# Gate rows of the first experts: one by TensorE instead of two, the second by a DMA load of its own

## The chip, the cores and the metric

One Trainium2 chip, all 8 of its cores. The metric is the device time of the slowest core in microseconds. Each core runs the same program on its own data and no core waits for another.

## The reference, cut to what matters

One transformer layer on x of 4 sequences x 1024 tokens x 256 channels: linear attention over 16 heads, then a mixture of experts. Each core computes 512 tokens (half a sequence; it reads the other half for the sums over keys).

```python
x = x + attention(layernorm(x))              # q, k softmax, state = k^T v, out = q state, layernorm, Wo
x2 = layernorm(x)
topk_idx, topk_w = router(x2, gate_w, bias_e)        # 4 of 16 experts, by groups of 4; weights sum to 2.5
combine = zeros(T, 16); combine[rows, topk_idx] += topk_w
routed = sum over e of combine[:, e, None] * (relu2(x2 @ up_w[e].T) @ down_w[e].T)
shared = relu2(x2 @ shared_up.T) @ shared_down.T     # relu2(x) = relu(x)**2
out = x + routed + shared
```

Every expert is computed for every token; a gate weight of zero drops what the router did not pick.

## The kernel before, in words

Each operand of a large product is held as two parts, hi and lo, so that a product takes three passes on TensorE (hi x hi, lo weights x hi, hi weights x lo), each over two blocks of 128 channels: a group of 6 matmuls.

The feed-forward part runs over 20 chunks of 128 hidden units: chunks 0 to 3 are the shared part, chunks 4 to 19 are experts 0 to 15 (chunk j = expert j - 4). up(j) (L506) makes the hidden units of chunk j, 128 units x 512 tokens, in one of four PSUM banks. For an expert, VectorE's weigh(j) reads them twice: relu times the gate row of the expert (L1050), then relu times that (L1054), which gives gate * relu(h)^2 in another bank; ScalarE's square(j) copies it to y_hi (L717), VectorE's y_low(j) takes the rest, y_lo (L1061). down(j) (L541) multiplies y by the down weights into two accumulating banks, 5 and 6. The profile names the reused buffers by their first use: e_chan is weigh's first result, xT_hi is y_hi, xT_lo is y_lo.

The order on TensorE is written out by hand: up(0) to up(6), g_turn, g_rows(0), g_rows(1), up(7), down(0) to down(3), then up(8), down(4), up(9), down(5) and so on, with down four chunks behind up; the last two chunks by thirds of the output (down_late, L552). up(j) waits until the bank of chunk j - 4 has been read; down(j) waits for y_hi(j), and ahead of its third pass for y_lo(j). down(0) also waits for as many gate row copies as there are rows by TensorE (g_rows_out, PE_SPREAD), since a row may stand in bank 5 or 6.

The gate row of an expert is needed as 128 partitions x 512 tokens, the same row in every partition. The router ends on VectorE with the weights as tokens x experts (r_root). From there two ways lead to the rows:

- by TensorE: g_rows(e) (L495) spreads the row with four transposing matmuls of 128 tokens (8 instructions in the profile's count for one row, 16 for two), ScalarE's g_rows_copy(e) (L743) copies the bank to its place in one of two slots of four rows (xn for experts 0 to 3 and 8 to 11, e_tok for 4 to 7 and 12 to 15). Experts 0 and 1 go this way.
- by DRAM: g_turn (L487) and g_out (L739) bring the weights to 16 rows of 512 on chip, SyncE writes them to g_dram (L278), waits for that, and loads them back with partition broadcast (g_load, L272): rows 2 and 3 (512 KB), rows 4 to 7, 8 to 11, 12 to 15 (1024 KB each). A load into a slot that is in use waits until the old rows have been used (weighed, L270). weigh waits for the load whose first row it uses.

SyncE's queue in this stage, in order: write g_dram, rows 2 and 3, rows 4 to 7, weight loads f_load(8) and f_load(9) (L261, 512 KB each, for chunks 16 to 19; each waits until POOL's w_lo of the chunks that held its slot is done), rows 8 to 11, rows 12 to 15, the stores of the output.

ScalarE's order there (loop over j at its end): relu of the shared chunks, at j = 2 g_out and g_rows_copy(0), square(2), g_rows_copy(1), and f_split_hi(j + 6), which makes w_hi of the weights six chunks ahead (L686); POOL follows with w_lo (L1158). VectorE's order: y_low(0) to y_low(3), then weigh(4), weigh(5), y_low(4), weigh(6), y_low(5) and so on.

Of the kernel before, what the change touches and what calls it, by code (L numbers as in the profile page):

```python
# [40 lines left out]
ENDS = ((0, slice(0, 512)), (1, slice(0, 256)), (1, slice(256, 512)))  # L41
END_BANK = (0, 3, 4)
LATE = 2
PE_SPREAD = 2
G_LOADS = ((PE_SPREAD, 4), (4, 8), (8, 12), (12, 16))
G_BANK, SPREAD_BANK = 5, (6, 5)


def layer_kernel(nc, x, weights, rows, columns, identity, masks, out):
# [11 lines left out]
    GB = 4  # L61
# [4 lines left out]
    with ExitStack() as ctx:  # L66
# [3 lines left out]
        def sem(name):  # L70
            return ctx.enter_context(nc.semaphore(name))
# [126 lines left out]
        g_rows_full, g_rows_out = sem("g_rows_full"), sem("g_rows_out")  # L198
        g_spread = [sem(f"g_spread{k}") for k in range(len(G_LOADS))]
        weighed = sem("weighed")  # L200
# [17 lines left out]
        def f_lo_done(j):  # L218

            return f_w_lo, j + 1  # L220

        def g_of(e):

            return g_slots[(e // GB) % 2][:, e % GB, :]
# [14 lines left out]
        @block.sync  # L239
        def _(sp):  # L240
            own = x[0:TOK, :].rearrange("(p t) c -> p t c", t=OWN)
            other = x[TOK:SEQ, :].rearrange("(p t) c -> p t c", t=OWN)
            sp.dma_start(x_tok[:, 0:2, :], own[:, 0:2, :]).then_inc(x_in[0], 16)
            sp.dma_start(x_tok[:, 2:4, :], own[:, 2:4, :]).then_inc(x_in[1], 16)
            sp.dma_start(raw_k[:], weights[:, 0:PIECE]).then_inc(k_in, 16)
            sp.dma_start(x_tok[:, 4:6, :], other[:, 0:2, :]).then_inc(x_in[2], 16)
            sp.dma_start(x_tok[:, 6:8, :], other[:, 2:4, :]).then_inc(x_in[3], 16)
            sp.dma_start(raw_q[:], weights[:, PIECE:2 * PIECE]).then_inc(q_in, 16)
            sp.dma_start(col_c[:], columns).then_inc(columns_in, 16)
            sp.dma_start(row_c[:], rows.partition_broadcast(P)).then_inc(rows_in, 16)  # L250
            sp.dma_start(mask_c[:], masks).then_inc(mask_in, 16)
            sp.dma_start(raw_o[:].rearrange("p k c -> p (k c)"), weights[:, 3 * PIECE:4 * PIECE]).then_inc(o_in, 16)
            sp.dma_start(raw_v[:].rearrange("p k c -> p (k c)"), weights[:, 2 * PIECE:3 * PIECE]).then_inc(v_in, 16)

            def f_load(load):
                if load >= SLOTS:

                    for j in range((load - SLOTS) * PER_LOAD, (load - SLOTS + 1) * PER_LOAD):
                        sp.wait_ge(*f_lo_done(j))
                at = (4 + load * PER_LOAD) * PIECE  # L260
                sp.dma_start(raw_f[:, load % SLOTS, :], weights[:, at:at + PER_LOAD * PIECE]).then_inc(  # L261
                    f_in[load % SLOTS], 16)

            def g_load(n):

                lo, hi = G_LOADS[n]
                if n == 0:
                    sp.wait_ge(g_saved, 16)
                if lo >= 2 * GB:

                    sp.wait_ge(weighed, hi - 2 * GB)
                sp.dma_start(g_slots[(lo // GB) % 2][:, lo % GB:lo % GB + hi - lo, :],  # L272
                             g_dram[lo:hi, :].partition_broadcast(P)).then_inc(g_spread[n], 16)

            for load in range(8):
                f_load(load)
            sp.wait_ge(gT_out, 1)
            sp.dma_start(g_dram, g_chan).then_inc(g_saved, 16)  # L278
            for n in range(2):
                g_load(n)  # L280
            f_load(8)
            f_load(9)
            g_load(2)
            g_load(3)
            for n, (c, tokens) in enumerate(ENDS):
                sp.wait_ge(summed, n + 1)
                sp.dma_start(out[c * P:(c + 1) * P, tokens], out_chan[:, c, tokens]).then_inc(stored, 16)
            sp.wait_ge(stored, 16 * len(ENDS))

        @block.tensor  # L290
        def _(pe):
# [190 lines left out]
            def g_turn():  # L482
                pe.wait_ge(weight_done, 1)

                pe.wait_ge(x1T_out, KC)
                for t in range(OWN):
                    mm = pe.transpose(bank[0:E, G_BANK, t * P:(t + 1) * P], r_root[:, t, 0:E], ident)  # L487
                mm.then_inc(gT_full, 1)

            def g_rows(e):  # L490

                if SPREAD_BANK[e] == G_BANK:
                    pe.wait_ge(gT_out, 1)
                for t in range(OWN):
                    mm = pe.matmul(bank[:, SPREAD_BANK[e], t * P:(t + 1) * P],  # L495
                                   r_root[:, t, e:e + 1].broadcast_to([P, P]), ident, start=True, stop=True)
                mm.then_inc(g_rows_full, 1)
# [31 lines left out]
            def down(j):  # L529
                if j == 0:  # L530

                    pe.wait_ge(g_rows_out, PE_SPREAD)
                passes = [(w_hi, y_hi), (w_lo, y_hi), (w_hi, y_lo)]
# [78 lines left out]
            g_turn()  # L612
            for e in range(PE_SPREAD):
                g_rows(e)
# [11 lines left out]
        def _(act):  # L626
# [57 lines left out]
            def f_split_hi(j):  # L684
                act.wait_ge(*f_loaded(j))
                a.activation(w_hi[:, f_columns(j)], f_raw(j), ACT.Copy).then_inc(f_w_hi, 1)  # L686
# [13 lines left out]
            def relu(j):  # L700

                act.wait_ge(hid_full, j + 1)
                a.activation(u[:, j % HB, :], bank[:, HID_BANKS[j % len(HID_BANKS)], :], ACT.Relu).then_inc(
                    relu_done, 1)

            def square(j):
                y = bank[:, Y_BANKS[j % YR], :]
                act.wait_ge(*hid_read(j))
                if j < SHARED:
                    if j >= YR:  # L710

                        act.wait_ge(y_lo_done, j - YR + 1)
                    a.activation(y, u[:, j % HB, :], ACT.Square).then_inc(squared, 1)
                    act.wait_ge(squared, j + 1)
                if j >= HB:
                    act.wait_ge(y_used, j - HB + 1)
                a.activation(y_hi[:, j % HB, :], y, ACT.Copy).then_inc(y_hi_done, 1)  # L717
# [19 lines left out]
            def g_out():  # L737
                act.wait_ge(gT_full, 1)
                a.activation(g_chan, bank[0:E, G_BANK, :], ACT.Copy).then_inc(gT_out, 1)  # L739

            def g_rows_copy(e):
                act.wait_ge(g_rows_full, e + 1)
                a.activation(g_of(e), bank[:, SPREAD_BANK[e], :], ACT.Copy).then_inc(g_rows_out, 1)  # L743
# [60 lines left out]
            for j in range(CH):  # L804

                for ahead in ([0], [1], list(range(2, SHARED)))[j] if j < 3 else []:
                    relu(ahead)
                if j == 2:
                    g_out()
                    g_rows_copy(0)  # L810
                square(j)
                if j == 2:
                    g_rows_copy(1)
                if 2 <= j < CH - AHEAD:
                    f_split_hi(j + AHEAD)

        @block.vector
        def _(dve):
# [218 lines left out]
            def weigh(j):  # L1037

                e = j - SHARED
                dve.wait_ge(hid_full, j + 1)  # L1040

                if j - HB < SHARED:
                    dve.wait_ge(squared, j - HB + 1)
                if e < PE_SPREAD:
                    dve.wait_ge(g_rows_out, e + 1)
                for n, (lo, _) in enumerate(G_LOADS):
                    if e == lo:
                        dve.wait_ge(g_spread[n], 16)
                hid = bank[:, HID_BANKS[j % len(HID_BANKS)], :]
                v.scalar_tensor_tensor(out=u[:, j % HB, :], in0=hid, scalar=0.0, in1=g_of(e), op0=ALU.max,  # L1050
                                       op1=ALU.mult).then_inc(weighed, 1)
                dve.wait_ge(weighed, e + 1)
                dve.wait_ge(y_lo_done, j - YR + 1)
                v.scalar_tensor_tensor(out=bank[:, Y_BANKS[j % YR], :], in0=hid, scalar=0.0, in1=u[:, j % HB, :],  # L1054
                                       op0=ALU.max, op1=ALU.mult).then_inc(rooted, 1)
# [199 lines left out]
```

## Time and profile before

| what | value |
| --- | --- |
| time, median of 3 runs | 110.19 us (109.64 to 110.93) |
| the profiled execution's own time | 110.27 us |
| its span on the slowest core, core 3 | 108.5 us |
| spans of cores 0 to 7 | 107.4, 107.2, 107.4, 108.5, 108.3, 107.9, 108.0, 107.8 us |
| busy: PE, PEld, DVE, ACT, POOL | 102.9, 89.3, 78.0, 52.7, 36.5 us |
| HBM read, written | 11.57 MB, 0.56 MB |

The profile is of one execution, on its slowest core unless a core is named. PE is TensorE's matmul, PEld its weight load (which runs beside it), DVE VectorE, ACT ScalarE, SPq SyncE's DMA issues. All times in it are counted from the start of the span; the execution's own time has 1.8 us beyond the span.

### The profile page before, as it was taken

To read this page: it belongs to the slowest core of one execution; us is meant where nothing else is said; L and a number is where in the kernel's file an instruction comes from. 1 tells how busy PE (TensorE), PEld (TensorE's weight loads), DVE (VectorE), ACT (ScalarE), POOL (GpSimd) and SP (SyncE) were. 2 spreads that over 40 slices of the span, in tenths; PEclk is the share of its full clock that TensorE was granted. 3 is DMA by queue.
4 is the path that set the end of the run, shared out by engine and by line. 5 is a ranking of instruction groups with operands and counts; after the bars stand their busy time and mean duration, and the time that the engine had idled before them with its cause. 6 is when DMAs were issued, how large, how long until landed. Compare 5 with 4: busy or idle time off the path is not lost.

```text
span 108.5 us, 1762 instructions; the slowest of 8 cores (107.2 to 108.5 us)
## 1 busy us (share of the span) xinstructions
PE 102.9 (95%) x606; PEld 89.3 (82%) x606; DVE 78.0 (72%) x204; ACT 52.7 (49%) x115; POOL 36.5 (34%) x35
## 2 busy tenths in 40 slices
PE   6988899999999999999999999999999999999990
PEld 6985689879999899797988788888888888888880
DVE  0459998897946788942687259999977777777481
ACT  4124628769654457645882957456444422222200
POOL 0002471459695400039000084775764400000000
PEclk9999999999999999999999999999999999999999
DMA  2899899500600500003720069979456000000005
GB/s 70 184 258 172 155 320 379 224 0 0 193 3 12 187 0 0 0 0 86 211 95 0 12 116 186 329 218 307 207 121 266 0 0 0 0 6 0 0 0 193
DMA packets 4216, 12.24 MB, mean 113 GB/s; under 512 B 608, under 2 KB 1120, under 8 KB 3824
## 3 DMA queue, kind: packets, MB, share of 16 engines
q1 hardware_dynamic: 4064, 12.06, 38.6%
q8 instruction: 5, 0.08, 0.3%
q10 hardware_dynamic: 144, 0.07, 0.2%
q14 instruction: 3, 0.02, 0.1%
HBM read 11.57 MB, written 0.56 MB: 112 GB/s over the span
## 4 chain that ended last, share of the span: by engine, by line
PE 86%; DMA 5%; DVE 3%; ACT 2%; issue 1%; SPq 0%; DVEq 0%
PE bank L506 27%; PE bank L541 23%; PE bank L384 7%; PE bank L312 5%; DMA x_tok<-x 5%; PE bank L443 3%; PE bank L341 3%; PE bank L552 3%; PE bank L295 2%; PE bank L431 2%; PE bank L495 2%; PE bank L468 1%; PE bank L302 1%; PE bank L376 1%; ACT f_hi L697 1%; PE bank L397 1%
## 5 line engine op out<-in xcount | busy, mean ns | idle before, releaser
L1158 POOL TENSOR_TENSOR w_lo<-raw_f,w_hi 128x512 fp32r<-128x512 f32 x20 | 25.7, 1292 | 34.6 <-ACT w_hi L686 21.9
L717 ACT ACTIVATE xT_hi<-bank 128x512 fp32r<-128x512 f32 x20 | 12.0, 599 | 22.4 <-DVE bank L1054 22.2
L1061 DVE TENSOR_TENSOR xT_lo<-bank,xT_hi 128x512 fp32r<-128x512 f32 x20 | 13.5, 681 | 3.9 <-ACT xT_hi L717 3.8
L506 PE MATMUL bank<-f_hi,w_hi 128*128 128x512 f32 (+1 forms) x48 | 13.5, 363 | 0.5 <-ACT f_hi L697 0.5
L506 PE MATMUL bank<-f_lo,w_hi 128*128 128x512 f32 (+1 forms) x48 | 13.3, 358 | 0.0
L506 PE MATMUL bank<-f_hi,w_lo 128*128 128x512 f32 (+1 forms) x48 | 13.1, 353 | 0.0
L686 ACT ACTIVATE w_hi<-raw_f 128x512 fp32r<-128x512 f32 x20 | 12.3, 626 | 0.0
L295 PE MATMUL bank<-ones_c 128*128 128x128 f32 x70 | 10.5, 311 | 1.4 <-DVE eps_c L1065 1.1
L1054 DVE SCALAR_TENSOR_TENSOR bank<-bank,e_chan 128x512 f32<-128x512 f32 x16 | 11.2, 699 | 0.5
L541 PE MATMUL bank<-xT_hi,w_hi 128*128 128x512 f32 x36 | 11.2, 392 | 0.0
L295 PEld LDWEIGHTS bank<-ones_c 128*128 128x128 f32 x70 | 9.9, 224 | 1.6 <-DVE eps_c L1065 1.1
L541 PE MATMUL bank<-xT_hi,w_lo 128*128 128x512 f32 x36 | 11.1, 390 | 0.0
L541 PE MATMUL bank<-xT_lo,w_hi 128*128 128x512 f32 x36 | 11.1, 389 | 0.0
L506 PEld LDWEIGHTS bank<-f_hi,w_hi 128*128 128x128 f32 x48 | 8.3, 189 | 2.0 <-ACT f_hi L697 0.9
L506 PEld LDWEIGHTS bank<-f_lo,w_hi 128*128 128x128 f32 x48 | 8.5, 188 | 1.7 <-DVE f_lo L980 0.4
L506 PEld LDWEIGHTS bank<-f_hi,w_lo 128*128 128x128 f32 x48 | 8.5, 189 | 1.3
L541 PEld LDWEIGHTS bank<-xT_hi,w_hi 128*128 128x128 f32 x36 | 6.7, 188 | 1.7 <-ACT xn L743 0.4
L384 PE MATMUL bank<-e_tok,xn 128*128 128x128 f32 x64 | 7.7, 277 | 0.2 <-ACT e_tok L675 0.2
L541 PEld LDWEIGHTS bank<-xT_lo,w_hi 128*128 128x128 f32 x36 | 6.8, 188 | 1.4
L541 PEld LDWEIGHTS bank<-xT_hi,w_lo 128*128 128x128 f32 x36 | 6.8, 188 | 1.4
L384 PEld LDWEIGHTS bank<-e_tok,xn 128*128 128x128 f32 x64 | 7.4, 192 | 0.5 <-ACT e_tok L675 0.5
L1050 DVE SCALAR_TENSOR_TENSOR e_chan<-bank,e_tok 128x512 f32<-128x512 f32 x8 | 5.5, 688 | 2.9 <-PE bank L506 2.8
(156 smaller groups left out, 176.3 us busy)
## 6 DMA issues: line engine op xcount, KB each, us to landing
raw_f<-weights SPq DMA_DIRECT2D x10, 512.0 KB, 7.0
e_tok<-g_dram SPq DMA_DIRECT2D x2, 1024.0 KB, 7.8
x_tok<-x SPq DMA_DIRECT2D x4, 256.0 KB, 5.9
xn<-g_dram SPq DMA_DIRECT2D x1, 1024.0 KB, 9.0
xn<-g_dram SPq DMA_DIRECT2D x1, 512.0 KB, 6.3
row_c<-rows SPq DMA_DIRECT2D x1, 392.0 KB, 11.0
raw_k<-weights SPq DMA_DIRECT2D x1, 256.0 KB, 6.3
raw_q<-weights SPq DMA_DIRECT2D x1, 256.0 KB, 7.7
```

The source lines that it names most:

```text
L295: pe.matmul(bank[:, at, 0:P], ones_c[:], ones_c[:], start=True, stop=True)
L312: mm = pe.matmul(bank[:, K_BANK[h][c], :], w[:, at:at + P], a[:, k, h * TOK:(h + 1) * TOK], start=first, stop=last)
L341: mm = pe.matmul(dst, a[:, k, t * P:(t + 1) * P], w[:, w_at + k * C:w_at + (k + 1) * C], start=first and n == 0, stop=n == 3 * KC - 1, ski ...
L384: mm = pe.matmul(bank[:, XE_BANK[c][k], c * P:(c + 1) * P], xn[:, t, k * P:(k + 1) * P], e_tok[:, t, c * P:(c + 1) * P], start=t == 0, sto ...
L506: mm = pe.matmul(bank[:, HID_BANKS[j % len(HID_BANKS)], tokens], w[:, at:at + P], a[:, k, tokens], start=n == 0, stop=n == 3 * KC - 1)
L541: mm = pe.matmul(bank[:, DOWN_BANKS[c], :], w[:, col:col + P], part[:, j % HB, :], start=j == 0 and n == 0, stop=j == CH - LATE - 1 and n ...
L686: a.activation(w_hi[:, f_columns(j)], f_raw(j), ACT.Copy).then_inc(f_w_hi, 1)
L717: a.activation(y_hi[:, j % HB, :], y, ACT.Copy).then_inc(y_hi_done, 1)
L1050: v.scalar_tensor_tensor(out=u[:, j % HB, :], in0=hid, scalar=0.0, in1=g_of(e), op0=ALU.max, op1=ALU.mult).then_inc(weighed, 1)
L1054: v.scalar_tensor_tensor(out=bank[:, Y_BANKS[j % YR], :], in0=hid, scalar=0.0, in1=u[:, j % HB, :], op0=ALU.max, op1=ALU.mult).then_inc(ro ...
L1061: v.tensor_tensor(y_lo[:, j % HB, :], bank[:, Y_BANKS[j % YR], :], y_hi[:, j % HB, :].bitcast(F32), ALU.subtract).then_inc(y_lo_done, 1)
L1158: g.tensor_tensor(w_lo[:, f_columns(j)], f_raw(j), w_hi[:, f_columns(j)].bitcast(F32), ALU.subtract).then_inc(f_w_lo, 1)
```

## The change

TensorE spreads the row of expert 0 only (PE_SPREAD = 1), through bank 6. Row 1 becomes a DMA load of its own, 256 KB, the first after g_dram is written; rows 2 and 3 follow at once. The load of rows 4 to 7 first waits until row 1 has landed. down(0) waits for one gate row copy instead of two, weigh(5) (expert 1) for the semaphore of the new load, and ScalarE's second gate row copy after square(2) is gone.

```diff
--- before.py
+++ after.py
@@ -41,9 +41,9 @@
 ENDS = ((0, slice(0, 512)), (1, slice(0, 256)), (1, slice(256, 512)))
 END_BANK = (0, 3, 4)
 LATE = 2
-PE_SPREAD = 2
-G_LOADS = ((PE_SPREAD, 4), (4, 8), (8, 12), (12, 16))
-G_BANK, SPREAD_BANK = 5, (6, 5)
+PE_SPREAD = 1
+G_LOADS = ((PE_SPREAD, 2), (2, 4), (4, 8), (8, 12), (12, 16))
+G_BANK, SPREAD_BANK = 5, (6,)
 
 
 def layer_kernel(nc, x, weights, rows, columns, identity, masks, out):
@@ -266,6 +266,9 @@
                 lo, hi = G_LOADS[n]
                 if n == 0:
                     sp.wait_ge(g_saved, 16)
+                if lo == GB:
+
+                    sp.wait_ge(g_spread[0], 16)
                 if lo >= 2 * GB:
 
                     sp.wait_ge(weighed, hi - 2 * GB)
@@ -276,12 +279,12 @@
                 f_load(load)
             sp.wait_ge(gT_out, 1)
             sp.dma_start(g_dram, g_chan).then_inc(g_saved, 16)
-            for n in range(2):
+            for n in range(3):
                 g_load(n)
             f_load(8)
             f_load(9)
-            g_load(2)
             g_load(3)
+            g_load(4)
             for n, (c, tokens) in enumerate(ENDS):
                 sp.wait_ge(summed, n + 1)
                 sp.dma_start(out[c * P:(c + 1) * P, tokens], out_chan[:, c, tokens]).then_inc(stored, 16)
@@ -809,8 +812,6 @@
                     g_out()
                     g_rows_copy(0)
                 square(j)
-                if j == 2:
-                    g_rows_copy(1)
                 if 2 <= j < CH - AHEAD:
                     f_split_hi(j + AHEAD)
```

## Rows read from the trace of the kernel before

**Rows 1.** The page, part 4: shares of the chain that ended last, by engine.

```profile
...
PE 86%; DMA 5%; DVE 3%; ACT 2%; issue 1%; SPq 0%; DVEq 0%
...
```

**Rows 2.** Chain of waits in order of time: start us, us, what.

```profile
...
58.70 1.83 PE bank L495 x16
60.53 1.40 PE bank L506 x6
61.93 5.71 PE bank L541 x24
67.64 1.36 PE bank L506 x6
...
```

**Rows 3.** Timeline, 59 to 64 us: start us, us, engine, line, operation [idle before].

```profile
...
59.63 0.60 ACT L743 ACTIVATE xn<-bank 128x512 f32<-128x512 f32 x1 [0.31 <-PE bank L495]
...
60.29 0.71 PE L506 MATMUL bank<-f_hi,w_hi 128*128 128x512 f32 x2
...
60.84 0.62 PE L506 MATMUL bank<-f_hi,w_lo 128*128 128x512 f32 x2
...
61.25 0.59 ACT L743 ACTIVATE xn<-bank 128x512 f32<-128x512 f32 x1
...
61.89 0.30 PEld L541 LDWEIGHTS bank<-xT_hi,w_hi 128*128 128x128 f32 x2 [0.40 <-ACT xn L743]
...
63.38 0.62 PE L541 MATMUL bank<-xT_hi,w_hi 128*128 128x512 f32 x2
...
```

**Rows 4.** Timeline, 65 to 79 us, VectorE and weight loads of down(4), down(7).

```profile
...
65.44 0.68 DVE L1050 SCALAR_TENSOR_TENSOR e_chan<-bank,xn 128x512 f32<-128x512 f32 x1
...
66.77 0.68 DVE L1061 TENSOR_TENSOR xT_lo<-bank,xT_hi 128x512 fp32r<-128x512 f32 x1
...
69.52 0.41 PEld L541 LDWEIGHTS bank<-xT_lo,w_hi 128*128 128x128 f32 x2
...
71.29 0.68 DVE L1050 SCALAR_TENSOR_TENSOR e_chan<-bank,e_tok 128x512 f32<-128x512 f32 x1
...
72.61 0.68 DVE L1061 TENSOR_TENSOR xT_lo<-bank,xT_hi 128x512 fp32r<-128x512 f32 x1
...
77.68 0.41 PEld L541 LDWEIGHTS bank<-xT_lo,w_hi 128*128 128x128 f32 x2
...
```

**Rows 5.** Timeline of SyncE's DMA issues, 61 to 66 us.

```profile
...
60.97 0.34 SPq L272 DMA_DIRECT2D xn<-g_dram  x1
61.35 0.43 SPq L272 DMA_DIRECT2D e_tok<-g_dram  x1
65.44 4.35 SPq L261 DMA_DIRECT2D raw_f<-weights  x2
...
```

**Rows 6.** L272's landings: core 3 first two loads, third, fourth; cores 4, 2 first two.

```profile
...
DMA to landing us min/median/max: 6.3/8.0/9.7
...
DMA to landing us min/median/max: 9.0/9.0/9.0
...
DMA to landing us min/median/max: 5.9/5.9/5.9
...
DMA to landing us min/median/max: 7.0/8.5/10.0
...
DMA to landing us min/median/max: 4.6/6.1/7.5
...
```

**Rows 7.** Windows, last column GB/s, from the first load's issue: core 3; last core 4.

```profile
...
60.97:64.84 3.87, 3.87 (x18) 2.88 (x17) 1.98 (x4) 3.00 (x6) 2.06 (x2) 1.00 0.37 62
60.97:66.34 5.37, 5.37 (x24) 4.11 (x23) 3.45 (x6) 3.77 (x8) 2.58 (x2) 1.00 0.60 102
60.97:67.27 6.30, 6.30 (x29) 4.88 (x28) 4.38 (x7) 4.49 (x9) 3.09 (x3) 1.00 0.69 127
61.00:63.00 2.00, 2.00 (x10) 1.34 (x9) 0.69 (x1) 1.97 (x5) 0.57 (x1) 1.00 0.00 0
...
60.70:66.07 5.37, 5.37 (x24) 4.11 (x23) 3.41 (x6) 3.77 (x8) 2.59 (x2) 1.00 0.60 96
...
```

## The prediction

> **What bounds the kernel now.** I read the page first: the span is 108.5 us, and the chain of waits that ended last lies on TensorE for 86% of it [rows 1]. The same chain in order of time shows the stretch that the change touches: 16 matmuls of L495 (both gate rows) take 1.83 us, the six of up(7) 1.40 us, then down(0) to down(3) take 5.71 us for 24 matmuls, and from there each group of six takes 1.36 us, up and down by turns, until the late products [rows 2]. So from 58.7 us to the end nothing but TensorE's own order of instructions sets the time, with one small wait in it: the timeline shows that the weight load of down(0) stood 0.40 us for the ACT copy L743 [rows 3]. Whatever leaves TensorE's order there comes off the end, as long as VectorE (which makes y_lo for each down) and the gate rows from DRAM keep up. The timeline of the later stage tells how much room they have [rows 4], the queue's issues when the loads start [rows 5], and the views of L272 and of the windows how long a load takes to land and what moves meanwhile [rows 6, 7].
>
> **What is removed on TensorE and ScalarE.** g_rows(1) goes, 8 of the 16 matmuls of L495: 1.83 / 2 = 0.915 us, all on the path [rows 2]. g_rows_copy(1) goes, an ACT copy that began at 61.25 and took 0.59 us; down(0) waited for it and began at 61.89 [rows 3]. What is left to wait for is the first copy, 59.63 to 60.23, and up(7) will not have ended then. The sum is easiest between two pitches: up(7) began at 60.29, down(1) at 63.38, that is 3.09 us for twelve matmuls [rows 3]; two undisturbed groups take 2 x 1.36 = 2.72, but up(7) opens slowly (its first pair took 0.10 longer), which stays. So the wait is worth 3.09 - 2.72 - 0.10 = 0.27 us. Together 0.915 + 0.27 = 1.18 us. Bounds of the wait's part: nothing (if the slow opening of down(0) is its own and not the wait's, and the 0.40 only lay beside the last matmuls) to 0.40; I take 0.27 since the pitch is what the chain adds up.
>
> ScalarE comes 0.6 us earlier from there on: y_hi(3), y_low(3) and the weighing of expert 0 (whose row still comes by TensorE) follow it. The weighing of expert 1 began at 65.44 [rows 4] and would now begin at 64.84. This by itself is worth nothing, since TensorE doesn't wait for it.
>
> **What is added: row 1 by DMA.** The queue's first load after the round trip of the 16 rows was issued at 60.97 and the second 0.38 us later [rows 5]; ScalarE's g_out, on which both hang, does not move. Now the first is row 1 alone (256 KB, was 512 KB for rows 2 and 3), the second rows 2 and 3 (512 KB), and the third, rows 4 to 7 (1024 KB), waits on the queue until row 1 has landed. Two limits follow, counted from 60.97.
>
> Row 1. VectorE is in order: y_low(4) stands behind the weighing of expert 1, and from its start at 65.44 to the end of y_low(4), 66.77 + 0.68 = 67.45, are 2.01 us. down(4) needs y_lo(4) in its third pass, whose weight load was at 69.52 [rows 4]. With TensorE 1.18 earlier the weighing must begin by 69.52 - 1.18 - 2.01 = 66.33. So row 1 costs nothing at all if it lands within 3.87 us (64.84), delays only VectorE up to 5.36 us, and each us beyond that is a us of TensorE. What landing is to be expected: no load of 256 KB stands in this stage, so I bound it by bytes. Core 3 moved 62 GB/s x 3.87 = 240 KB in the first 3.87 us and 102 x 5.37 = 548 KB in 5.37, core 4 moved 96 x 5.37 = 516 KB [rows 7]. If row 1 goes first, it is in at 256 KB, about 4.0 us; if it shares evenly with rows 2 and 3 behind it, at 512 KB, about 5.2 to 5.4 us. The old first load landed after 6.3 us in core 3 [rows 6], when 127 x 6.3 = 800 KB had moved for its 512 [rows 7], a ratio of 1.56; the same ratio puts row 1 at 400 KB, about 4.6 us. I take 4.6: VectorE 0.7 us late, TensorE not at all. The far ends are the landings of the nearest rows: 4.6 us at best (core 2) and 7.0 at worst (core 4) for twice the bytes [rows 6]; a gain beyond zero is excluded, since nobody on the path waits for the row sooner.
>
> Of order, the Trainium skill (DMA: Bandwidth & Descriptors, "Queues, rings and completion order") says that each DMA engine takes the descriptors of one ring in order; by that alone row 1 would land at its own 256 KB, in time everywhere. The trace agrees only in part, since at the landing of the first load half as much again had moved.
>
> Rows 4 to 7. Queued behind the new wait are the weight loads f_load(8) and (9) and the row loads 8 to 11 and 12 to 15. f_load(8) was issued at 65.44 [rows 5], held by POOL, so a wait that ends at 65.6 holds it by 0.2 us; its chunks are split six chunks ahead, so that is hidden. The four-row load itself moves from 61.35 to 60.97 + 4.6 = 65.6. Its first user, the weighing of expert 4, began at 71.29, and y_low(7) ended 2.00 us later (72.61 + 0.68); down(7) loads its third pass at 77.68 [rows 4]. The limit is 77.68 - 1.18 - 2.00 = 74.50, that is 13.5 us after 60.97 for both landings together. Four-row loads took 9.7 us (issued behind the first load), 9.0 (rows 8 to 11, behind 512 KB of weights) and 5.9 (alone) in core 3 [rows 6]. The new one has the rest of rows 2 and 3 ahead and f_load(8) behind it; by the nearest row, 9.0, it is 4.6 + 9.0 = 13.6, at the limit; with less contention, 7.5, it is 12.1. I take 8.2, midway between 9.0 and the mean 7.45 of 9.0 and 5.9: 12.8, so VectorE stands some 3 us and TensorE not. VectorE then makes it up: its chunk takes (71.29 - 65.44) / 3 = 1.95 us, TensorE's pair of groups 2.72.
>
> The sum is -1.18 us against the profiled execution's 110.27 (span 108.5 and 1.8 around it): 109.1. The median of the runs is 110.19, 0.08 lower, so the forecast is 109.0. One per cent is 1.1 us, about what a measurement here can tell from no change, and the gain sits almost on it.
>
> **Rivals.** (A) Forecast, both loads inside their limits: 109.0, own range 108.7 to 109.4 (the wait's bounds give 109.3 and 108.9, the runs' spread the rest). Chance 0.62.
> (B) Part is given back: row 1 lands at 5.4 to 6.3 us or both at 13.6 to 14.6, so TensorE stands 0.1 to 1.1 us in the third pass of down(4) or down(7). Time 109.1 to 110.1, say 109.6. For it: even sharing lands row 1 right at the limit, and 9.0 lands the four rows there. Against: these are slow cores; the fast ones have moved 512 KB long before. Chance 0.23.
> (C) Slower: a load's landing is set by something other than its own bytes, so row 1 needs as long as two rows did, and the four rows now stand in series behind it. Core 3 with its own numbers: 6.3 + 9.0 = 15.3, 1.8 us past the limit, net +0.6, 110.8. Core 4, whose span of 108.3 us is 0.2 shorter: 7.0 + 10.0 = 17.0, 3.5 past, net +2.3 - 0.2, 112.3. It decides from a sum of 13.5 + 1.18 = 14.7 us (a loss) and of 15.8 us (over 1%, 111.3). For it: from 61 to 63 us core 3 moved 0 GB/s with both loads issued [rows 7], so a fixed part is there. Against: 512 KB landed in 4.6 us in core 2. Chance 0.12.
> (D) The change gives only the matmuls: TensorE meets another wait right there (ScalarE's first copy, y_lo(0)) and the 0.27 stays: 110.19 - 0.92 = 109.3. The copy ended at 60.23, the end of up(7) will be near 60.8, so it would have to be something that the trace hides. Chance 0.03.
>
> From these: faster by over 1% 0.42 (two thirds of A), within 1% 0.45 (the rest of A, B, D and the mild end of C), slower by over 1% 0.13 at most, the far end of C with what is unforeseen. The range is 108.7 to 110.8: it holds A, B, D and C as far as core 3's own numbers.
>
> **What would show it.** L495 with 8 matmuls and 0.92 us, no idle before down(0), down(0) to down(3) in 5.44 us instead of 5.71, and the same 1.36 us afterwards: right. VectorE should show a wait for DMA before the weighing of expert 1 (under 1.5 us) and of expert 4 (2 to 4 us), where core 3 had none. Wrong would be idle time of TensorE's weight loads in L541 behind VectorE's y_low near 68 or 76 us (B, C), a row 1 that takes over 5.4 us to land, or a four-row load issued later than 66.3 us. If VectorE shows no wait at expert 4 at all, my landing times were too long.

## The result and the profile after

The changed kernel takes 109.08 us (median of 20 runs, 108.62 to 110.52), the kernel before in runs beside it 110.5 us (109.57 to 111.73). The ratio is 0.9892, 95% interval 0.987 to 0.9913: 1.1% or 1.2 us faster (the two medians by themselves lie 1.4 us apart). The forecast was 109.0 us, -1.18 us. The ratios, here and below, leave out executions that took over 1.5% longer than the fastest of their kernel.

The profiled execution took 109.07 us. First the page's head, part 1 and the shares of the chain that ended last, on core 7, now the slowest:

```profile
span 107.3 us, 1746 instructions; the slowest of 8 cores (106.2 to 107.3 us)
...
PE 101.7 (95%) x598; PEld 88.4 (82%) x598; DVE 78.1 (73%) x204; ACT 52.1 (49%) x114; POOL 36.7 (34%) x35
...
PE 86%; DMA 5%; DVE 3%; ACT 2%; issue 1%; SPq 0%; DVEq 0%
...
```

Against [rows 1] the shares are the same; the span is 107.3 us instead of 108.5 and PE has 598 instructions instead of 606. The chain of waits in order of time (start us, us, what) shows where it went:

```profile
...
58.21 0.44 PE bank L490 x4
58.65 0.89 PE bank L498 x8
59.54 1.40 PE bank L509 x6
60.93 5.44 PE bank L544 x24
66.37 1.36 PE bank L509 x6
67.73 1.37 PE bank L544 x6
...
```

L498 is L495 of before: 8 matmuls, 0.89 us instead of 16 in 1.83 [rows 2], so 0.94 less. down(0) to down(3) take 5.44 us instead of 5.71, 0.27 less, which is four times 1.36. Together 1.21 us, and behind it the pitch is 1.36 us a group as before. The timeline of the same stretch on core 7:

```profile
...
60.54 0.42 PEld L544 LDWEIGHTS bank<-xT_hi,w_hi 128*128 128x128 f32 x2
...
60.92 0.81 SPq L275 DMA_DIRECT2D xn<-g_dram  x2
...
66.10 0.32 SPq L275 DMA_DIRECT2D e_tok<-g_dram  x1
66.20 0.69 DVE L1051 SCALAR_TENSOR_TENSOR e_chan<-bank,xn 128x512 f32<-128x512 f32 x1 [1.21 <-DMA xn<-g_dram]
...
67.54 0.68 DVE L1062 TENSOR_TENSOR xT_lo<-bank,xT_hi 128x512 fp32r<-128x512 f32 x1
...
68.27 0.40 PEld L544 LDWEIGHTS bank<-xT_lo,w_hi 128*128 128x128 f32 x2
...
```

down(0)'s weight load (60.54) has no idle time before it, where [rows 3] had 0.40. Row 1 landed and VectorE, after 1.21 us of waiting for the DMA, began on expert 1 at 66.20; in [rows 4] it did not wait. y_low(4) ended at 67.54 + 0.68 = 68.22 and down(4)'s third pass loaded its weights at 68.27. TensorE did not stop, but there was nothing to spare. The later limit, at down(7):

```profile
...
73.29 0.69 DVE L1051 SCALAR_TENSOR_TENSOR e_chan<-bank,e_tok 128x512 f32<-128x512 f32 x1 [0.94 <-PE bank L509]
...
74.62 0.68 DVE L1062 TENSOR_TENSOR xT_lo<-bank,xT_hi 128x512 fp32r<-128x512 f32 x1
...
76.44 0.41 PEld L544 LDWEIGHTS bank<-xT_lo,w_hi 128*128 128x128 f32 x2
...
```

VectorE's 0.94 us are put down to a PE bank, but up(8) had long ended; the four rows landed at 66.10 + 7.1 = 73.2 us. y_low(7) ended at 75.30, the third pass of down(7) came at 76.44, so 1.1 us of room is left. The landings (min/median/max in us, rows 1 and rows 2 and 3 together, then rows 4 to 7; in [rows 6] they were 6.3/8.0/9.7 for rows 2 and 3 and rows 4 to 7):

```profile
...
DMA to landing us min/median/max: 5.2/6.1/7.0
...
DMA to landing us min/median/max: 7.1/7.1/7.1
...
```

In the eight cores row 1 landed after 3.6 to 5.2 us (mean 4.4) and the four rows 10.5 to 12.3 us after the first issue. No core of this execution shows idle time of TensorE behind y_low.

### The profile page after: what moved, and what is told of

Read it like the earlier page. It is cut to its first block, busy times and chain, and to the rows that moved or that the text cites. A ratio compares the mean times of both kernels' runs of the same rounds, so it can differ in the third digit from the quotient of the medians.

```text
span 107.3 us, 1746 instructions; the slowest of 8 cores (106.2 to 107.3 us)
## 1 busy us (share of the span) xinstructions
PE 101.7 (95%) x598; PEld 88.4 (82%) x598; DVE 78.1 (73%) x204; ACT 52.1 (49%) x114; POOL 36.7 (34%) x35
## 4 chain that ended last, share of the span: by engine, by line
PE 86%; DMA 5%; DVE 3%; ACT 2%; issue 1%; SPq 0%; DVEq 0%
PE bank L509 27%; PE bank L544 23%; PE bank L387 7%; PE bank L315 6%; DMA x_tok<-x 5%; PE bank L446 3%; PE bank L344 3%; PE bank L555 3%; PE bank L298 2%; PE bank L434 2%; PE bank L471 1%; PE bank L305 1%; PE bank L379 1%; ACT f_hi L700 1%; PE bank L400 1%; PE bank L426 1%
## 5 line engine op out<-in xcount | busy, mean ns | idle before, releaser
L509 PE MATMUL bank<-f_hi,w_hi 128*128 128x512 f32 (+1 forms) x48 | 13.5, 364 | 0.5 <-ACT f_hi L700 0.5
L298 PE MATMUL bank<-ones_c 128*128 128x128 f32 x70 | 10.5, 311 | 1.3 <-DVE eps_c L1066 1.1
```

Source lines behind the costliest of these rows:

```text
L298: pe.matmul(bank[:, at, 0:P], ones_c[:], ones_c[:], start=True, stop=True)
L509: mm = pe.matmul(bank[:, HID_BANKS[j % len(HID_BANKS)], tokens], w[:, at:at + P], a[:, k, tokens], start=n == 0, stop=n == 3 * KC - 1)
```

## The experiments

All are edits of the changed kernel; each ratio is to the kernel before, run beside it on the same chip. "Landing" is from a load's own issue.

**Without the new wait.**

```diff
-                if lo == GB:
-
-                    sp.wait_ge(g_spread[0], 16)
```

> The changed kernel without the new wait of the four-row load, so that it is issued right behind row 1 and rows 2 and 3. My theory (row 1's landing goes by the bytes that move ahead of it, and VectorE has 5.36 us before TensorE waits): row 1 lands after 4.0 to 5.8 us in the cores instead of 3.6 to 5.2, TensorE waits at most 0.4 us ahead of down(4)'s third pass, ratio to the kernel before 0.989 to 0.994. Rival (the wait is what keeps row 1 in time; without it row 1 lands like the first load of before, 6 to 7.5 us): TensorE stands 0.6 to 2.1 us there and the ratio is 0.995 or more.

Measured: 0.9982 (0.996 to 1.0005), most of the gain gone. Timeline of its slowest core, core 1:

```profile
...
62.05 0.81 SPq L272 DMA_DIRECT2D xn<-g_dram  x2
...
62.91 0.43 SPq L272 DMA_DIRECT2D e_tok<-g_dram  x1
...
68.16 0.69 DVE L1048 SCALAR_TENSOR_TENSOR e_chan<-bank,xn 128x512 f32<-128x512 f32 x1 [2.03 <-DMA xn<-g_dram]
...
70.22 0.30 PEld L541 LDWEIGHTS bank<-xT_lo,w_hi 128*128 128x128 f32 x2 [0.90 <-DVE xT_lo L1059]
...
```

```profile
...
DMA to landing us min/median/max: 6.0/7.7/11.1
...
```

Issued at 62.05 and, the four rows, at 62.91; row 1 landed after 6.0 us, VectorE began expert 1 at 68.16, and the weight load of down(4)'s third pass stood 0.90 us. Row 1 landed after 3.9 to 6.4 us in the cores, mean 5.5 instead of 4.4, and six of the eight cores show such idle time (0.30 to 1.27 us). The ratio is the rival's and my theory's numbers were too mild, though the landings lie between the two: the wait, which looks like a cost, is what keeps row 1 inside its limit. And it costs the four rows nothing: they land 10.3 to 12.5 us after the first issue without it and 10.5 to 12.3 with it.

**Row 1 behind rows 2 and 3.**

```diff
                 lo, hi = G_LOADS[n]
-                if n == 0:
+                if n == 1:
                     sp.wait_ge(g_saved, 16)
...
-            for n in range(3):
+            for n in (1, 0, 2):
                 g_load(n)
```

> The changed kernel with rows 2 and 3 issued first and row 1 0.4 us behind them. Theory (limit of 5.36 us from the first issue): row 1 lands 5.5 to 7.0 us after the first issue, TensorE's weight load of down(4)'s third pass stands 0.2 to 1.6 us for VectorE's y_low, ratio 0.993 to 1.003; the pause is the landing minus 5.4 in each core. Rival (VectorE's room is larger than I worked out, or a load of 256 KB lands early wherever it stands): no pause on TensorE, ratio 0.989.

Measured: 1.0002 (0.9977 to 1.0026). Timeline of its slowest core, core 3:

```profile
...
60.74 0.81 SPq L275 DMA_DIRECT2D xn<-g_dram  x2
...
67.40 0.69 DVE L1051 SCALAR_TENSOR_TENSOR e_chan<-bank,xn 128x512 f32<-128x512 f32 x1 [2.58 <-DMA xn<-g_dram]
...
69.46 0.30 PEld L544 LDWEIGHTS bank<-xT_lo,w_hi 128*128 128x128 f32 x2 [1.42 <-DVE xT_lo L1062]
...
```

Row 1 landed 6.15 us after its own issue, 6.53 us after the first one, and TensorE's weight load stood 1.42 us. In core 1 it was 5.6 us and 0.48; the six cores with 4.1 to 5.2 us, sooner than the 5.5 that I had expected at least, show none. So a limit is there. From the first issue to the third pass of down(4) are 69.46 - 60.74 = 8.72 us, in the changed kernel 68.27 - 60.92 = 7.35; the difference, 1.37 us, is the pause, so the limit is 6.53 - 1.37 = 5.2 us, not 5.36. Core 5 without the wait says the same: landing 6.4, pause 1.22, limit 5.2. Rows 2 and 3, now the first load, landed after 3.5 to 5.9 us, mean 4.4, as soon as row 1 does in that place with half the bytes.

**The four-row load waits for rows 2 and 3 too.**

```diff
                 if lo == GB:
                     sp.wait_ge(g_spread[0], 16)
+                    sp.wait_ge(g_spread[1], 16)
```

> The changed kernel with the four-row load waiting for rows 2 and 3 as well. Theory (limit of 13.5 us for the sum, at down(7)'s third pass): rows 2 and 3 land 5.5 to 7.3 us after the first issue, the four rows 6 to 7.5 us later, sum 12 to 14.5, so the fast cores show no pause and the slow ones up to 1.0 us at down(7); ratio 0.989 to 0.997. Rival (less outstanding, so the four rows land much sooner, sum as now 12.3): ratio 0.989 and no pause in any core. Other rival (the limit lies lower): pauses in cores whose sum is under 13.3.

Measured: 0.9962 (0.9938 to 0.9986). Timeline of core 0, the slowest:

```profile
...
60.34 0.82 SPq L275 DMA_DIRECT2D xn<-g_dram  x2
...
67.86 0.32 SPq L275 DMA_DIRECT2D e_tok<-g_dram  x1
...
75.22 0.69 DVE L1051 SCALAR_TENSOR_TENSOR e_chan<-bank,e_tok 128x512 f32<-128x512 f32 x1 [3.36 <-DMA e_tok<-g_dram]
...
77.28 0.30 PEld L544 LDWEIGHTS bank<-xT_lo,w_hi 128*128 128x128 f32 x2 [1.41 <-DVE xT_lo L1062]
...
```

The four rows were issued at 67.86, 7.5 us after the first load, and landed 7.3 us later, a sum of 14.8; VectorE waited 3.36 us and down(7)'s third pass stood 1.41. Core 1 had 13.9 and 0.67 us. The other six had 13.0 or less and no idle time. About two thirds of the gain are given back. The limit of 13.5 us is confirmed (14.8 - 1.4 = 13.4).

**The second row's matmuls put back, its copy not.**

```diff
             for e in range(PE_SPREAD):
                 g_rows(e)
+            pe.wait_ge(gT_out, 1)
+            for t in range(OWN):
+                pe.matmul(bank[:, G_BANK, t * P:(t + 1) * P],
+                          r_root[:, t, 1:2].broadcast_to([P, P]), ident, start=True, stop=True)
```

> The changed kernel with the second row's eight matmuls put back on TensorE (into bank 5, behind the wait for g_out as before), but without the copy by ScalarE and without anything waiting for it; row 1 still comes by DMA. Theory: L498's sixteen matmuls take 1.8 us again, down(0) to down(3) 5.44 us, so 0.27 us less than before and 0.9 more than changed: ratio 0.9975. Rival (the whole gain is matmul time, the wait was hidden): ratio 1.000 and down(0) to down(3) in 5.7 us. Rival (the gain has to do with the copy or the DMA, not TensorE): ratio near 0.989.

Measured: 0.9984 (0.9963 to 1.0005), an interval that holds both 0.9975 and 1.000. The chain of waits on its slowest core (core 4) decides:

```profile
...
58.54 0.89 PE bank L498 x8
59.43 0.94 PE bank L620 x8
60.37 1.38 PE bank L509 x6
61.75 5.46 PE bank L544 x24
67.22 1.36 PE bank L509 x6
...
```

0.89 and 0.94 us for the two rows' matmuls, but 5.46 for down(0) to down(3), and 5.44 to 5.46 in all eight cores; before it was 5.71 to 5.76. From L498's start to up(8) are 8.68 us, before 8.94 [rows 2], changed 7.72. So the wait for the second copy was worth 8.94 - 8.68 = 0.26 us and the matmuls 8.68 - 7.72 = 0.96, each by itself.

**Rows 2 and 3 wait for row 1 as well.**

```diff
-                if lo == GB:
-
+                if 2 <= lo <= GB:
                     sp.wait_ge(g_spread[0], 16)
```

> The changed kernel with rows 2 and 3 waiting for row 1 as well, so that row 1 is alone on the queue; they and the four-row load are issued together when it has landed. Theory (what is issued behind row 1 delays it): row 1 lands after 3.0 to 4.0 us in every core instead of 3.6 to 5.2. Rows 2 and 3 then land 4.5 to 6.5 us later with the four rows behind them, 7.5 to 10.5 us after the first issue; their limit, by down(5)'s third pass, is 8.1 us, so most cores show a pause there of up to 2 us: ratio 0.993 to 1.005. Rival (row 1's landing is its own latency and not shared): row 1 lands as in the changed kernel, up to 5.2 us, and the pauses are about a microsecond longer, ratio 1.003 or more.

Measured: 1.0389 (1.035 to 1.0428), far above my range; the rival had said 1.003 or more. Row 1, alone on its queue, landed after 3.0 to 4.9 us, mean 4.1, and not after the 4.0 at most that I expected. With 512 KB behind it the mean was 4.4 in the changed kernel and 4.2 in each of the two runs before this one, so this run does not show that 512 KB delay it: here too the rival was nearer. Rows 2 and 3 then took 4.5 to 7.4 us with the four rows behind them, so six of eight cores passed their limit, core 5 by far:

```profile
...
73.53 0.69 DVE L1051 SCALAR_TENSOR_TENSOR e_chan<-bank,xn 128x512 f32<-128x512 f32 x1 [5.45 <-DMA xn<-g_dram]
...
75.60 0.30 PEld L544 LDWEIGHTS bank<-xT_lo,w_hi 128*128 128x128 f32 x2 [4.57 <-DVE xT_lo L1062]
...
```

```profile
...
75.60 0.85 PE bank L544 x2
76.45 2.56 PE bank L509 x6
79.01 1.64 PE bank L544 x6
80.65 1.36 PE bank L509 x6
...
```

Rows 2 and 3 came 12.4 us after the first issue; down(5)'s third pass came 14.57 us after it where the changed kernel had 10.08, a pause of 4.5 us (limit 7.9, worked out 8.1). That is not all: in the chain the rest of the interrupted group took 0.85 us, the next group 2.56 and the one after 1.64 instead of 1.36. The windows of core 5 (last columns: granted clock, DMA share, GB/s) show why:

```profile
...
71.00:75.00 4.00, 0.45 (x3) 0.03 (x1) 1.44 (x3) 0.01 (x1) 0.00 (x0) 1.00 0.97 252
75.00:76.00 1.00, 0.40 (x2) 0.36 (x3) 1.00 (x2) 1.00 (x2) 0.00 (x0) 1.00 1.23 373
76.00:77.00 1.00, 1.00 (x4) 0.80 (x3) 0.97 (x3) 0.19 (x2) 0.82 (x1) 0.53 0.87 168
...
78.00:79.00 1.00, 1.00 (x4) 0.81 (x3) 0.91 (x2) 0.03 (x1) 0.90 (x1) 0.50 0.97 213
79.00:80.00 1.00, 1.00 (x5) 0.82 (x4) 1.00 (x3) 0.48 (x1) 0.38 (x1) 0.77 1.01 307
80.00:81.00 1.00, 1.00 (x6) 0.80 (x6) 0.97 (x3) 0.63 (x2) 0.29 (x1) 1.00 0.89 299
...
```

TensorE had done next to nothing for 4 us, at a granted clock of 1.00; just after it began again, at 76 us, the clock fell to 0.5, the 1.2 GHz level, and it was back at 1.0 before 80 us. From the pause's end at 75.60 to the next regular group at 80.65 are 5.05 us for work that takes 0.45 + 2 x 1.36 = 3.17, so 1.9 us are lost on top of the 4.5. Not all of that is the clock: after the pause of the run that waits for two loads, where no clock fell, the same work took 0.74 + 1.40 + 1.37 = 3.51 us. So 0.3 us is a slow opening and the clock cost 1.5 us. I had priced a pause by its length alone.

**No row by TensorE.** PE_SPREAD = 0, rows 0 and 1 as loads of 256 KB each, ahead of rows 2 and 3 (the four-row load waits for row 0); down(0) waits for g_out, and ScalarE's g_rows_copy(0) is gone.

```diff
-PE_SPREAD = 1
-G_LOADS = ((PE_SPREAD, 2), (2, 4), (4, 8), (8, 12), (12, 16))
-G_BANK, SPREAD_BANK = 5, (6,)
+PE_SPREAD = 0
+G_LOADS = ((PE_SPREAD, 1), (1, 2), (2, 4), (4, 8), (8, 12), (12, 16))
+G_BANK, SPREAD_BANK = 5, ()
...
-                    pe.wait_ge(g_rows_out, PE_SPREAD)
+                    pe.wait_ge(gT_out, 1)
```

> One step further: no gate row by TensorE, row 0 is a 256 KB load of its own ahead of row 1, the second g_rows and its copy are gone too; down(0) waits for g_out. Theory: TensorE saves another 0.9 us up to up(8), but up(8) needs the bank that VectorE's weighing of expert 0 reads, which gives row 0 only 3.0 us from the issue; it lands after 3.6 to 5.2, so TensorE stands 0.6 to 2.2 us there in each core (down(0) to down(3) still in 5.44 us), and the slowest core nets -0.9 + 1.5: ratio to the kernel before 0.990 to 1.003. Rival (the room is larger, or row 0 lands in 3 us since it is small): no pause, ratio 0.981.

Measured: 1.0043 (0.9999 to 1.0087), just outside my range, on the slow side. The ratio says less than the executions do: the twelve spread from 110.1 to 112.4 us, and their median is 111.5 us, 0.8% above the kernel before. Timeline of core 2, the slowest:

```profile
...
60.86 1.29 SPq L275 DMA_DIRECT2D xn<-g_dram  x3
...
65.52 0.69 DVE L1050 SCALAR_TENSOR_TENSOR e_chan<-bank,xn 128x512 f32<-128x512 f32 x1 [2.80 <-DMA xn<-g_dram]
...
67.06 0.30 PEld L509 LDWEIGHTS bank<-f_hi,w_hi 128*128 128x128 f32 x2 [2.03 <-issue]
...
72.48 0.30 PEld L544 LDWEIGHTS bank<-xT_lo,w_hi 128*128 128x128 f32 x2 [0.55 <-DVE xT_lo L1061]
...
```

Row 0 landed after 4.5 us, VectorE began expert 0 at 65.52, up(8)'s weight load stood 2.03 us (VectorE's second reading of the bank ended at 66.95, just ahead of it), and later rows 2 and 3 came too late as well, 0.55 us at down(5). Every core stood 0.69 to 2.03 us at up(8), with landings of 3.2 to 4.5 us: a limit of 2.5 us, not 3.0. The 0.9 us saved are given back twice over in the slowest core. The executions differ in the clock as well: in nine of the twelve, the four longest among them, one to five cores, on either die, had a mean granted clock of 0.981 to 0.985, the figure of the cores of the run above whose clock fell to 0.50 (0.983 to 0.985). The profiled execution, 110.39 us, is not one of them (0.998 at least), so their traces are missing; by the mean clocks the pauses at up(8) cost clock in most executions.

**Row 4 issued early.** Row 4 as its own load of 256 KB behind rows 2 and 3, rows 5 to 7 with the wait (the loop that issues the loads ahead of the weights runs over the added loads too, here and in the next two).

```diff
-G_LOADS = ((PE_SPREAD, 2), (2, 4), (4, 8), (8, 12), (12, 16))
+G_LOADS = ((PE_SPREAD, 2), (2, 4), (4, 5), (5, 8), (8, 12), (12, 16))
...
-                if lo == GB:
+                if lo == GB + 1:
```

> The changed kernel with row 4 (256 KB) taken out of the load that waits and issued at once behind rows 2 and 3; rows 5 to 7 (768 KB) keep the wait. Theory (row 1 is delayed in proportion to the bytes queued behind it; 512 KB behind it: 3.6 to 5.2 us, 1536 KB behind it: 3.9 to 6.4 us): with 768 KB behind it it lands after 3.7 to 5.5 us, pauses of at most 0.3 us, ratio 0.989 to 0.993. Rival (a third load outstanding is what counts, whatever its size): row 1 lands as without the wait, 5.4 to 6.4 us in most cores, ratio 0.996 to 1.000.

Measured: 0.9903 (0.9874 to 0.9933). Row 1 landed after 3.2 to 5.1 us, mean 4.4, no idle time of TensorE behind y_low in any core. A third load of 256 KB outstanding does not matter; the rival falls.

**The same bytes behind row 1 in smaller loads, no wait.**

```diff
-G_LOADS = ((PE_SPREAD, 2), (2, 4), (4, 8), (8, 12), (12, 16))
+G_LOADS = ((PE_SPREAD, 2), (2, 4), (4, 6), (6, 8), (8, 12), (12, 16))
...
-                if lo == GB:
-
-                    sp.wait_ge(g_spread[0], 16)
```

> The changed kernel without the wait, but with rows 4 to 7 as two loads of 512 KB issued at once behind rows 2 and 3: the same 1536 KB behind row 1 as in the run without the wait, in smaller pieces per row of the destination (4 KB instead of 8 KB). Theory (bytes queued behind row 1 within its flight delay it, whatever their shape): row 1 lands after 3.9 to 6.4 us, mean near 5.5, pauses ahead of down(4)'s third pass in most cores, ratio 0.995 to 1.001. Rival (the large pieces of the four-row load take the engines' time ahead of the last pieces of row 1): mean near 4.4, no pause above 0.2 us, ratio 0.989.

Measured: 0.998 (0.9949 to 1.0012). Timeline of core 3, the slowest:

```profile
...
60.85 0.81 SPq L272 DMA_DIRECT2D xn<-g_dram  x2
...
67.02 0.69 DVE L1048 SCALAR_TENSOR_TENSOR e_chan<-bank,xn 128x512 f32<-128x512 f32 x1 [2.09 <-DMA xn<-g_dram]
...
69.09 0.30 PEld L541 LDWEIGHTS bank<-xT_lo,w_hi 128*128 128x128 f32 x2 [0.94 <-DVE xT_lo L1059]
...
```

Row 1 landed after 5.8 to 6.2 us in all eight cores, mean 6.0, and each stood 0.66 to 1.10 us at down(4). The size of the pieces is not the cause; the mean is even above the 5.5 that was expected. With four loads of 256 KB instead (edit as above with (4, 5), (5, 6), (6, 7), (7, 8)):

> The same with rows 4 to 7 as four loads of 256 KB (2 KB pieces), issued one behind the other without a wait, the last some 2.5 us behind row 1. Theory (bytes): part of them comes too late to matter, so row 1 lands after a mean of 4.8 to 5.5 us, pauses up to 0.8 us in the slow cores, ratio 0.992 to 1.000. Rival (size of the pieces): mean near 4.3, no pauses, ratio 0.989. In both the later issue of the weights costs nothing.

Measured: 0.9948 (0.9916 to 0.9981). Row 1 landed after 3.4 to 3.9 us in four cores, which did not stop, and after 5.7 to 5.9 in the other four, which stood 0.56 to 0.77 us; mean 4.7, just under the theory's 4.8. Half of the gain is given back; the rival's numbers, 4.3 and no pause, do not fit.

Row 1's landing over all of these, by what is issued behind it in the first microseconds:

| behind row 1 | landing, mean (range) us | ratio |
| --- | --- | --- |
| nothing | 4.1 (3.0 to 4.9) | 1.0389, for other reasons |
| 512 KB (changed kernel) | 4.4 (3.6 to 5.2) | 0.9892 |
| 768 KB | 4.4 (3.2 to 5.1) | 0.9903 |
| 1536 KB in five loads, issued over 2.3 us | 4.7 (3.4 to 5.9) | 0.9948 |
| 1536 KB in two loads (no wait) | 5.5 (3.9 to 6.4) | 0.9982 |
| 1536 KB in three loads of 512 KB | 6.0 (5.8 to 6.2) | 0.9980 |

The first three rows hardly differ more than like runs do (4.2 to 4.4 with 512 KB); what tells is 1536 KB. The load of rows 2 and 3 says the same: issued first with 256 KB behind it, it landed after a mean of 4.4 us, and in the kernel before, with 1024 KB behind it, after 4.6 to 7.5, mean 6.1. The windows from the first issue, four microseconds and to row 1's landing, show what moved meanwhile (last column GB/s); first the changed kernel's core 7, then core 1 without the wait:

```profile
...
60.92:64.92 4.00, 4.00 (x20) 3.30 (x19) 2.60 (x4) 2.50 (x5) 2.59 (x2) 1.00 0.31 80
60.92:66.08 5.16, 5.16 (x25) 4.26 (x24) 2.68 (x4) 3.56 (x7) 2.59 (x2) 1.00 0.61 137
...
62.05:66.05 4.00, 4.00 (x19) 3.30 (x19) 2.60 (x4) 2.51 (x5) 2.59 (x2) 1.00 0.22 42
62.05:68.04 5.99, 5.99 (x28) 4.94 (x28) 2.68 (x4) 3.62 (x7) 3.28 (x3) 1.00 0.31 89
...
```

At its landing 137 x 5.16 = 707 KB had moved in the one and 89 x 5.99 = 533 KB in the other: where row 1 came later, fewer bytes had gone. It was late since its own came late, at 42 GB/s against 80 in the first four microseconds. The trace's records of that core show row 1's 128 packets of 2 KB starting 1.90 to 5.58 us after the issue, and the first packet of the four rows (8 KB) at 6.90, after row 1 had landed. Cores 3 and 6 show the same; in the others some packets of the four rows had started by then (20 of 128 in core 5, where row 1 was latest). So the four rows delay row 1 even where they move no byte ahead of it.

## Why the prediction was right, and where its steps missed

**TensorE's share.** Right: the chain is TensorE's to the end and what leaves its order comes off it. 0.915 + 0.27 was forecast, 0.94 + 0.27 is there, and the run with the matmuls put back separates the two. Rival D falls: nothing took the wait's place at down(0).

**Row 1.** The landing was forecast at 4.6 us and is 4.4 in the mean, 5.2 at worst. The limit was mis-sized: 5.36 worked out, 5.2 measured in two runs. I had added instruction times and left out the steps between them: 0.12 us from the landing (66.08) to VectorE's start (66.20) and 0.05 from y_low's end (68.22) to the weight load (68.27). In the run with no row by TensorE, 3.0 worked out against 2.5 is a miss of the same kind, of which I know only a part. So the slowest core of the changed kernel stands on the limit and not 0.2 us inside it. Rival B was nearer than its price showed: the four runs in which row 1 lands later in some or all cores give back all or half of the gain. What the forecast did not weigh is what the wait itself does.

The way to 4.6 us was wrong, and that the number came out is luck. It took the bytes moved at the landing as 1.56 times the load's own (1.53 if KB are counted alike), a ratio from a kernel in which four more rows were queued behind; with those rows behind it row 1 takes 5.5 us, not 4.6. And no ratio holds: at row 1's landing 707 KB had moved in the changed kernel's core 7, 2.7 times its own, and 53 GB/s x 4.92 = 261 KB, its own alone, in the core where it landed after 4.92 us with nothing behind it. The Trainium skill (DMA: Bandwidth & Descriptors, "Queues, rings and completion order") says that each engine starts the descriptors of a ring in order, and adds that a later one may finish its write before an earlier one. The trace of core 1 without the wait agrees with the order, as all of row 1's packets started ahead of the first of the four rows, and shows nothing of those rows overtaking it. Why row 1's own packets come late with 1.5 MB queued behind them and not with 0.75 is not settled.

**Rows 4 to 7.** The limit of 13.5 us was right (13.4 by the run that waits for two loads). The load's landing was mis-sized: 8.2 us forecast, 6.4 to 8.2 measured, mean 7.15, 7.1 in core 7. So VectorE's wait for expert 4 was 0.9 us in core 7, 2.1 in core 1 and none that shows in core 6, where 2 to 4 were forecast. f_load(8) was held longer than the 0.2 us that I gave: it was issued 66.52 - 60.92 = 5.6 us after the first load instead of 65.44 - 60.97 = 4.5; TensorE shows no idle time for it, so it was hidden as said. What the forecast has no term for is rows 2 and 3: their limit, by down(5), is 7.9 us, and they landed after 5.1 to 7.6, in core 6 with 0.3 us to spare.

**Rival C**, the only one on the slower side, needed row 1 to land as late as two rows had in core 3, after 6.3 us. It came near that only where 1536 KB were queued behind it (up to 6.4 us), and not in the changed kernel (5.2). Its premise, that something other than the load's own bytes sets the landing, is borne out all the same: one row or two in first place landed after a mean of 4.4 us. The far side of the range, 110.8, was wide for what the cores show.

## What to carry to other kernels

When a transfer that something waits for shares a queue with bulk that nothing needs yet, hold the bulk back until the urgent one has landed: here that wait did not make the bulk land later and was worth most of the change's gain. Hold back only what has room: rows 2 and 3 held back as well cost 3.9%, and 256 KB more let through cost nothing that shows. Work that moves from the engine that bounds a kernel to a DMA is free only up to a limit that can be read ahead of time, from the first instruction in order on the helping engine to the one on the bounding engine; take it from start to start in the trace, since sums of durations came out 0.1 to 0.5 us too long. The second row could move and the first could not (2.5 us of room for a landing of 3.2 to 4.5), so the same step again loses what the first had won.

## What the runs showed of the hardware that I had not expected

A load of 256 KB that is alone on its queue takes 3.0 to 4.9 us to land in this stage, with all eight cores loading; with 512 or 768 KB behind it the means of the runs are 4.2 to 4.4 instead of 4.1, and 1536 KB in two or three loads add some 1.4 to 1.9, without moving ahead of it in the core whose packets are given above.

A pause of TensorE can cost more than its length. In the run where rows 2 and 3 wait for row 1, the matmuls stood 4.15, 3.49 and 2.25 us in cores 5, 4 and 1, and the granted clock fell to 0.50 in each; from the pause's end to the next regular group they took 1.4 to 1.6 us longer than after a pause without such a fall. In cores 6 and 2 the matmuls stood 2.73 and 2.43 us, longer than in core 1, and the clock at the restart stayed at 1.00. So the length alone does not decide; what else does stays open. In the profiled executions of the other runs, with idle time of the weight loads of up to 2.03 us, no core's mean granted clock was below 0.996, which the kernel before has too; but in nine of the twelve executions with no row by TensorE, and in one of the twelve with row 1 behind rows 2 and 3, it was 0.981 to 0.985 in one to five cores.
